# Merged weights of a feed-forward stage: rows 8 partitions apart, put in place by one transfer inside SBUF

**Profile.** The page is one execution under the profiler, slowest core; times in us unless marked ns, Lnnn a source line. Parts: engine busy times, 40 slices in busy tenths (PEclk is TensorE's granted clock), DMA queues, the critical chain, the costliest instruction groups (busy, mean ns, idle before and its releaser), DMA issues. The chain is left out here.

```text
span 2695.2 us, 61799 instructions
## 1 busy us (share of the span) xinstructions
PE 2488.2 (92%) x19656; PEld 2049.2 (76%) x19656; DVE 1883.5 (70%) x5964; ACT 1461.8 (54%) x4035; POOL 645.8 (24%) x1166
## 2 busy tenths in 40 slices
PE   6999999998999999999998999969998677999888
PEld 5788888887888798999997888846665465666666
DVE  5777777776667487888887766656775245777687
ACT  5888888886444355665555322324555243455544
POOL 0000000001111000110001110146773035777322
PEclk9999999999999899999999999979998788999999
DMA  3200000002000355555553000066553936555100
GB/s 121 34 1 1 0 0 0 1 1 67 1 1 1 119 158 156 171 169 165 167 164 102 1 1 0 1 192 162 150 150 78 208 74 157 151 151 151 29 15 16
DMA packets 196812, 221.53 MB, mean 82 GB/s; under 512 B 12900, under 2 KB 180212, under 8 KB 195076
## 3 DMA queue, kind: packets, MB, share of 16 engines
q1 hardware_dynamic: 196612, 219.11, 29.0%
HBM read 118.42 MB, written 100.12 MB: 81 GB/s over the span
## 5 line engine op out<-in xcount | busy, mean ns | idle before, releaser
L890 DVE TENSOR_REDUCE a_nmax<-bank 128x2 f32<-128x512 f32 x256 | 164.8, 686 | 147.8 <-PE bank L825 147.8
L1463 ACT ACTIVATE a_p<-a_p,a_nmax 128x256 f32<-128x256 f32 x256 | 128.3, 502 | 209.1 <-DVE a_nmax L1664 209.1
L313 POOL TENSOR_TENSOR delta<-y,arena 128x256 f32<-128x256 f32 x30 | 23.1, 772 | 850.8 <-ACT y L306 850.8
L2176 ACT ACTIVATE a_p<-bank 128x1024 f32<-128x1024 f32 (+1 forms) x256 | 193.4, 808 | 21.1 <-PE bank L2236 16.8
L1767 ACT ACTIVATE f_silu<-bank 128x512 f32<-128x512 f32 x128 | 76.7, 599 | 205.2 <-PE bank L153 204.6
L2116 POOL TENSOR_SCALAR_AFFINE_SELECT a_p<-a_p 128x512 f32<-128x512 f32 x256 | 163.6, 639 | 0.0
L2394 DVE TENSOR_REDUCE a_nmax<-bank 128x4 f32<-128x1024 f32 x128 | 155.4, 1214 | 3.5 <-PE bank L2223 3.5
L1144 ACT ACTIVATE f_hidden<-bank,arena 128x512 f32<-128x512 f32 x128 | 87.7, 686 | 127.1 <-PE bank L153 127.0
L1218 PEld LDWEIGHTS bank<-arena,f_hidden 128*128 128x128 f32 x1024 | 135.1, 193 | 22.6 <-issue 4.5
L1218 PE MATMUL bank<-arena,f_hidden 128*128 128x128 f32 x1024 | 144.6, 281 | 6.8 <-DVE f_acc L1285 3.0
L734 ACT CAST a_qk<-bank 128x256 fp32r<-128x256 f32 x256 | 95.1, 371 | 91.1 <-PE bank L153 91.1
(11 more groups left out here) (376 smaller groups left out, 7764.4 us busy)
## 6 DMA issues: line engine op xcount, KB each, us to landing
pos_dram<-a_pos SPq DMA_DIRECT2D x128, 383.0 KB, 2.9
a_stack<-rows_dram SPq DMA_DIRECT2D x128, 320.0 KB, 4.1
rows_dram<-a_cut SPq DMA_DIRECT2D x192, 192.0 KB, 2.5
a_shifted<-pos_dram SPq DMA_DIRECT2D x128, 256.0 KB, 2.7
merged_dram<-f_staged SPq DMA_DIRECT2D x16, 578.0 KB, 8.7
f_merged<-merged_dram SPq DMA_DIRECT2D x16, 578.0 KB, 10.2
gate<-gates_dram SPq DMA_DIRECT2D x32, 256.0 KB, 11.2
arena<-in_task SPq DMA_DIRECT2D x4, 1156.0 KB, 7.7
```

The costliest lines, as they stand in the source:

```text
L890: dve.tensor_reduce(nmax[:, at.ring(2), h, :], s_ps[h][:].rearrange("p (t k) -> p t k", t=NT), AX_X, ALU.max, negate=True).then_inc(s["nma ...
L1463: i = act.activation(p[:, at.ring(4), t, :], p[:, at.ring(4), t, :], ACT.Exp, bias=nmax[:, r, t:t + 1], accum_out=sums[:, r, t:t + 1])
L2176: act.activation(p[:, b4.ring(2), first:end], sT_ps[:, first:end], ACT.Exp).then_inc(s["exp"], 1)
```

**Old kernel.**

| | before |
|---|---|
| median of three runs | 2697.95 us (2694.12 to 2698.86) |
| the profiled execution's own time | 2697.07 us |
| its span | 2695.2 us |
| TensorE busy (matmul) | 2488.2 us, 92% of the span |
| VectorE busy | 1883.5 us, 70% |
| ScalarE busy | 1461.8 us, 54% |
| GpSimd busy | 645.8 us, 24% |
| queue of DMA transfers | 219.11 MB, 29.0% of 16 engines' span |

**Computes.**

```python
H, F, E = 128, 512, 8        # x: (16, 256, 128)
h = relu(einsum('bsh,oh->bso', x, gate_w1) + gate_b1)
g = (einsum('bso,eo->bse', h, gate_w2) + gate_b2).mean(axis=1)
mW1 = W1 + einsum('be,efh->bfh', g, TW1)
mb1 = b1 + g @ Tb1
mW2 = W2 + einsum('be,ehf->bhf', g, TW2)
mb2 = b2 + g @ Tb2
u = gelu(einsum('bsh,bfh->bsf', x, mW1) + mb1[:, None, :])
out = einsum('bsf,bhf->bsh', u, mW2) + mb2[:, None, :]
```

**Patch.** The rows of one merge are no longer 16 neighbours: merge r of a half makes the rows r, r + 8, r + 16, and so on, 8 partitions apart. The task weights are laid out for this before the kernel starts. One transfer takes the 128 rows of the staging buffer directly to their 16 partitions in SBUF, with the eight items of each row side by side, and the copy in DRAM is gone. A staging buffer is free when this one transfer has landed.

```diff
-        merged_dram = nc.dram_tensor("merged_dram", (2 * GROUPS, P, CAT), F32, kind="Internal").ap()
...
-        staged_by, out_of, placed = ([s[f"{x}{i}"] for i in range(2)] for x in ("staged", "out", "placed"))
+        staged_by, placed = ([s[f"{x}{i}"] for i in range(2)] for x in ("staged", "placed"))
...
             if j >= 2:
-                eng.wait_ge(out_of[j % 2], 16 * (j // 2))
+                eng.wait_ge(placed[j % 2], 16 * (j // 2))
             copy(staged[:, j % 2, :], merge_place(j)).then_inc(staged_by[j % 2], 1)
...
-                def put_in_place(j):
+                for j in range(2 * GROUPS):
                     half, r = j // GROUPS, j % GROUPS
-                    sp.wait_ge(out_of[j % 2], 16 * (j // 2 + 1))
-                    sp.dma_start(merged[ROWS * r:ROWS * (r + 1), HALF * half:HALF * (half + 1), :],
-                                 merged_dram[j].rearrange("(q b) c -> q b c", b=HALF)).then_inc(placed[j % 2], 16)
-
-                for j in range(2 * GROUPS):
                     wait_staged(sp, j)
-                    sp.dma_start(merged_dram[j], staged[:, j % 2, :]).then_inc(out_of[j % 2], 16)
-                    if j:
-                        put_in_place(j - 1)
-                put_in_place(2 * GROUPS - 1)
+                    sp.dma_start(merged[r:P:GROUPS, HALF * half:HALF * (half + 1), :],
+                                 staged[:, j % 2, :]).then_inc(placed[j % 2], 16)
...
-    o["task"] = task.reshape(8, 8, 16, -1).transpose(0, 2, 1, 3).reshape(P, 8, -1)
+    o["task"] = task.reshape(P, 8, -1)
```

More of the change, by code:

```diff
@@ L2456, in ffn2 @@
         names = NORMS + ("xn", "ht_mm", "ht", "gh_mm", "sum", "g_mm", "g", "spread", "merge_mm",
-                 "staged0", "staged1", "out0", "out1", "placed0", "placed1", "summed", "u_mm", "u", "y_mm", "biased", "weighted", "added")
+                 "staged0", "staged1", "placed0", "placed1", "summed", "u_mm", "u", "y_mm", "biased", "weighted", "added")
         s = signals(nc, ctx, "f2_", names)
-        staged_by, out_of, placed = ([s[f"{x}{i}"] for i in range(2)] for x in ("staged", "out", "placed"))
+        staged_by, placed = ([s[f"{x}{i}"] for i in range(2)] for x in ("staged", "placed"))
         LAG = 1
```

**Forecast.** The prediction took the DMA engines to bound the third feed-forward stage; 22 us ahead of the main loop and 11 us in it made 33 us, so 2698 - 33 = 2665 us, 8 times in 10 between 2650 and 2684.

**After the run.** Faster: a run takes 1.2% less time than it did.

The changed kernel takes 2661.64 us (median of four runs, 2658.82 to 2665.9), the kernel before beside it 2696.03 us (2690.95 to 2698.86). The ratio is 0.9876 with a 95% interval of 0.9854 to 0.9897: 34.4 us faster, within an interval of about 28 to 39 us. The profiled execution of the changed kernel took 2665.9 us, its span is 2664.1 us.

A forecast was written before the change was run, and what follows sets the result against it.

The forecast's parts named there:

- The limit of the stage: Third feed-forward stage, first eight merges: DMA engines set the pace, not TensorE, at a busy share of 1.04 and 242 GB/s.
- The cause: one trip fewer: Each merge sends 578 KB out to DRAM and back; the change drops one of two trips and its latency.
- the failed step: Each merge's trip was charged 591,872 B / 242 GB/s = 2.4 us of all engines, including the one remaining.
- The way to the other side: Transfer inside SBUF, 128 partitions into 16 places, might take 8 us a merge: kernel at 2718 us; slower: 0.06.
- The first half, 22 us sooner: Ahead of the main loop: last rows land near 2111 against 2139, 28 us; about 6 us go back, leaving 22.
- The turn of a buffer: Staging: two buffers turn round in about 1.3 + 4 = 5.3 us, 4 from issue to landing, at TensorE's own pace.
- The second half, 11 us: Main loop: the second half's add waits 12.31 us for the last load; with one short transfer about 11 us go.
- The sum: Whole kernel: both halves' savings, 33 us, reach the end because nothing behind the stage waits for anything else.

**Why the prediction was right in its number and, for the larger part, wrong in its cause.**

The main cause of the 34.4 us is the spacing of the rows, which speeds the writing into SBUF; the direct transfer is the smaller part. The stage is measured from VectorE's first copy into staging to its last bias add, in one profiled execution of each kernel. With rows 8 partitions apart and the detour over DRAM kept, it went from 144.6 to 121.8 us; with the direct transfer and 16 neighbouring rows kept, to 136.5 us; with both, to 117.5 us. Into 16 neighbouring partitions the direct transfer of 591,872 bytes took 5.3 us, 112 GB/s. The kernel before, which loads into the same neighbours, issued its loads at about that pace, one in (2134.12 - 2101.13) / 6 = 5.5 us:

```profile
2101.13 0.32 SPq L2501 DMA_DIRECT2D f_merged<-merged_dram  x1
...
2134.12 0.32 SPq L2501 DMA_DIRECT2D f_merged<-merged_dram  x1
```

With the rows 8 apart the direct transfer landed in 4.8 us in place of 9.0, with two in flight.

- **The limit of the stage: named rightly, read wrongly.** The prediction said that the DMA engines set the pace because they showed a busy share of 1.04 at 242 GB/s. That transfers set it holds, for the copies wait for them. But it went on to charge every trip 2.4 us "of all engines" at that rate, as if the share were a capacity that the trips divide among themselves. This is the step that failed. The share was 1.03 at 112 GB/s with the direct transfer to neighbours and 1.04 at 313 GB/s with the detour to spaced rows, so a busy engine can move few bytes or many. By share and rate the direct transfer takes an estimated 1.03 x 591,872 B / 112 GB/s = 5.4 us of all engines into neighbours, and 0.83 x 591,872 B / 190 GB/s = 2.6 us with the rows spaced. The forecast 2.4 us came out near only because of the spacing, to which the prediction gave no price; that is luck.
- **The cause: one trip fewer.** Wrong for the larger part. By the failed step the direct transfer alone should have brought the whole gain. Without the spacing it brought 8.1 of 27.1 us; putting as many bytes as before beside the changed kernel's transfers took back only 4.7 us (122.3 us); two trips with half of the bytes kept the stage as short as the changed kernel's (114.5 us), so the chain of two trips alone is not what made it long. The prediction never gave the spacing a term in the sum, although it was half of the change.
- **The way to the other side.** The prediction feared that a transfer from 128 partitions into 16 places might be slow, and put 8 us a merge on it. With neighbours it is slow, though at 5.3 us a merge, and the spacing is what keeps the changed kernel from it.
- **The first half, 22 us sooner.** The first add of the base weights came 52.0 us after the first staging copy before and 29.8 us after the change: 22.2 us, as forecast. The forecast laid this to the dropped trip; with the direct transfer to neighbours the add came only 6.1 us sooner, at 45.9 us. And the main loop's first activation came only 15.1 us sooner in the changed kernel, since ScalarE must first make a staging copy that waited 6.71 us for its buffer. With the direct transfer to neighbours it came some 4 us later than before. The turn of a buffer was estimated at 5.3 us, with 4 us to land; it took 6.4 us with 4.8 us to land and the copy, 3.2 us a merge against TensorE's 2.6.
- **The second half, 11 us.** Right, in the number and in the mechanism. The second wait of 12.31 us is gone, and the loop takes 76.8 us in place of 88.8: 12.0 us. Here the dropped trip is enough by itself: with the direct transfer to neighbours the wait was 0.91 us and the loop took 76.4 us. But it is not the only way, for with the detour kept and the rows spaced the wait was 2.83 us and the loop took 78.6 us.
- **The sum.** 33 us were forecast, and the stage gave 15.1 + 12.0 = 27.1 us. The profiled execution shows 4 us more outside the stage, in unchanged code; if the medians hold as much of it, the number 2665 came out near 2661.64 partly by chance.

By the Trainium skill, SBUF — State Buffer, section Door 1: The DMA port swizzle, 16 neighbouring partitions reach 4 of 16 ports and about 109 GB/s at most; the 112 GB/s measured here is 3% above that. By the formula of the same section of the Trainium skill, rows 8 apart, and rows 2 apart within 32 partitions, reach 8 ports. With the Trainium skill's 218 GB/s for 8 ports, and the fixed 2 us of its section The DMA setup-cost knee, an estimate for the landing is 591,872 B / 218 GB/s + 2 = 4.7 us; the traces show 4.8 us for rows 8 apart and 4.9 us for rows 2 apart.

Of the mechanism in the Trainium skill the runs show that the number of rows is not what counts (16 in all cases), nor whether they lie 2 or 8 apart, but that neighbours are slow. That it is the ports is not shown by the runs alone: a rule by which only rows that touch are slow would fit as well, and a layout that reaches more than 8 ports with 16 rows was not tried.

**What to carry to other kernels.**

Where a transfer writes only some partitions of SBUF, choose which ones: here transfers to 16 rows spread over 32 partitions or over all 128 landed in about half the time of those to 16 neighbours, and a host-side permutation of the weights was all that it cost. Before a full share of busy DMA engines is taken for a limit on bytes, compare its GB/s with another stretch: here the same share went with 112, 242 and 313 GB/s. When a change has two parts, give each a term of its own in the sum, and test the one that looks like bookkeeping. Ask it of each stretch apart: here the spacing decided the merges ahead of the loop, while in the loop either part alone removed most of a wait of 12.31 us.

**What the runs showed of the hardware that was not expected.**

- The DMA busy share stood at 1.02 to 1.04 in the merge stretches of four kernels whose rates ran from 112 to 313 GB/s, so it does not tell how near the engines are to what they can move.
- A slow transfer goes with slow ones beside it in its queue: stores of unchanged form landed in 8.7 us among loads into neighbouring partitions, and in 4.4 us among loads into spaced ones.
- A clearing by GpSimd of 128 x 9248 numbers took 7.81 us, and two of VectorE's normalising instructions of 128 x 128 numbers, which take 0.60 us together elsewhere, took 7.78 us beside it. The Trainium skill, SBUF — State Buffer, section Who interferes with whom, says that a VectorE instruction in a two-port mode and a GpSimd instruction shut each other out for the whole instruction. The rows agree; in which mode VectorE ran these instructions they do not show.
